# Seven score banks, used as trips of three and four banks in place of two, two and three

**Profile.** The page is one execution under the profiler, slowest core; times in us unless marked ns, Lnnn a source line. Parts: engine busy times, 40 slices in busy tenths (PEclk is TensorE's granted clock), DMA queues, the critical chain, the costliest instruction groups (busy, mean ns, idle before and its releaser), DMA issues. The chain is left out here.

```text
span 4063.9 us, 60981 instructions
## 1 busy us (share of the span) xinstructions
PE 3533.9 (87%) x22104; PEld 1291.1 (32%) x22104; DVE 1016.3 (25%) x2078; ACT 3056.4 (75%) x3002; POOL 299.4 (7%) x201
## 2 busy tenths in 40 slices
PE   6599999999999999999974696699999998996297
PEld 3222222222222222222223463323233232234154
DVE  6600000000000000000026434412324123136642
ACT  3399999999999999999951112499898998992011
POOL 3300000000000000000010342000000000001043
PEclk9799999999999999999987898799899998998599
DMA  5710003000120003000021344712212122014133
GB/s 175 206 28 14 14 13 61 14 14 8 35 46 8 14 14 65 9 14 14 10 73 62 93 104 147 232 22 51 50 34 54 28 43 58 14 28 136 38 100 71
DMA packets 154759, 225.13 MB, mean 55 GB/s; under 512 B 23312, under 2 KB 97680, under 8 KB 152208
## 3 DMA queue, kind: packets, MB, share of 16 engines
q1 hardware_dynamic: 142160, 204.19, 18.2%
q0 software_dynamic: 12288, 16.79, 2.5%
HBM read 127.30 MB, written 76.55 MB: 50 GB/s over the span
## 5 line engine op out<-in xcount | busy, mean ns | idle before, releaser
L836 ACT ACTIVATE a_probs<-a_scores 128x1024 f32<-128x1024 f32 (+1 forms) x1756 | 1861.6, 1469 | 35.4 <-PE a_scores L816 35.1
L796 PE MATMUL a_sums<-a_probs,a_values 128*32 128x512 f32 x8192 | 1102.5, 611 | 6.4 <-ACT a_probs L836 3.1
L836 ACT ACTIVATE b_probs<-b_scores 128x1024 f32<-128x1024 f32 (+1 forms) x908 | 967.6, 1308 | 53.5 <-DVE b_scores L872 27.5
L816 PE MATMUL a_scores<-a_q_split,a_k_split 50*128 50x512 f32 x4096 | 871.6, 462 | 80.2 <-ACT a_probs L836 41.5
L816 PEld LDWEIGHTS a_scores<-a_q_split,a_k_split 50*128 50x128 f32 x4096 | 376.2, 187 | 1026.9 <-ACT a_probs L836 857.9
L796 PE MATMUL b_sums<-b_probs,b_values 128*32 128x512 f32 (+3 forms) x4608 | 582.9, 586 | 4.0 <-ACT b_probs L836 2.0
L816 PE MATMUL b_scores<-b_q_split,b_k_split 50*128 50x512 f32 (+3 forms) x2304 | 467.9, 446 | 92.9 <-ACT b_probs L836 43.2
L858 DVE COPY a_out_sb<-a_sums 128x512 f32<-128x512 f32 x32 | 22.1, 692 | 1764.0 <-PE a_sums L796 1764.0
L816 PEld LDWEIGHTS b_scores<-b_q_split,b_k_split 50*128 50x128 f32 x2304 | 216.8, 190 | 570.1 <-ACT b_probs L836 434.6
L872 DVE TENSOR_TENSOR b_scores<-b_scores,b_band 128x256 f32<-128x256 f32 (+2 forms) x560 | 181.7, 398 | 687.8 <-PE b_scores L816 686.9
L796 PEld LDWEIGHTS a_sums<-a_probs,a_values 128*32 128x32 f32 x8192 | 161.7, 108 | 355.6 <-issue 333.6
(11 more groups left out here) (317 smaller groups left out, 2033.4 us busy)
## 6 DMA issues: line engine op xcount, KB each, us to landing
qk_parts<-a_part SPq DMA_DIRECT2D x64, 256.0 KB, 4.0
qk_parts<-b_part SPq DMA_DIRECT2D x64, 256.0 KB, 3.9
a_k_split<-qk_parts SPq DMA_DIRECT2D x96, 128.0 KB, 4.3
a_w<-in_w SPq DMA_DIRECT2D x24, 512.0 KB, 5.1
b_k_split<-qk_parts SPq DMA_DIRECT2D x96, 128.0 KB, 4.3
b_w<-in_w SPq DMA_DIRECT2D x24, 512.0 KB, 4.6
a_X<-in_x SPq DMA_DIRECT2D x16, 512.0 KB, 7.8
values<-a_v SPq DMA_DIRECT2D x8, 1024.0 KB, 4.4
```

Source lines behind the costliest of these rows:

```text
L796: last = nc.tensor.matmul(sums[h * 2 * HD:(h + 1) * 2 * HD, lo:lo + w], values[:, k, h * 2 * HD:(h + 1) * 2 * HD], probs[trip % PROBS][:, ...
L816: last = nc.tensor.matmul(scores[t % DEPTH][:, at:at + w], k_split[head_rows(h, ROWS), h // 2, k * P:(k + 1) * P], q_split[head_rows(h, RO ...
L836: nc.scalar.activation(probs[t % PROBS][:, 0:n * QW], scores[t % DEPTH][:, 0:n * QW], ACT.Exp).then_inc(exp_done, 1)
```

**Timings so far.**

- time, median of 3 runs: 4067.51 us (4050.78 to 4070.44)
- profiled execution, own time: 4065.7 us
- profiled execution, span: 4063.9 us
- TensorE (PE) busy: 3533.9 us, 87%
- ScalarE (ACT) busy: 3056.4 us, 75%
- VectorE (DVE) busy: 1016.3 us, 25%
- exponentials of layer a (L836): 1756, 1861.6 us busy
- exponentials of layer b (L836): 908, 967.6 us busy

**Task.**

```python
x = x + attn_a(layernorm(x))   # 16 heads of 16, rotary q and k, no mask
x = x + ffn(layernorm(x))      # 8 experts, each takes its top 512 tokens
x = x + attn_b(layernorm(x))   # 16 heads of 16, causal, learned relative bias up to distance 128
x = x + ffn(layernorm(x))

# attn_a, per head:
dot = einsum('bhqd,bhkd->bhqk', q, k) / sqrt(16)
out = einsum('bhqk,bhkd->bhqd', softmax(dot), v)
```

**Patch.** The score buffers become two, of three and of four banks, in place of three, of two, two and three; all seven banks stay in use. `DEPTH` follows, and with it how far the values trail the scores. The number of `probs` buffers stays at six, now of three and four banks.

```diff
-TRIPS = (2, 2, 3)
+TRIPS = (3, 4)
 DEPTH = len(TRIPS)
-PROBS = 2 * DEPTH
+PROBS = 3 * DEPTH
```

**After the run.** The kernel now needs 1.6% more time.

With trips of three and four banks the kernel takes 4132.07 us (median of four executions, 4126.22 to 4134.6) against 4068.93 us before (median of four executions on the same occasion): a ratio of 1.0164, 95% interval 1.0133 to 1.0194, so 63 us slower. The profiled execution has a span of 4130.6 us, against 4063.9.

The account below looks back on a forecast made before the run. ScalarE was taken to set the pace in both attention stages. Saved instructions, far stretches of layers a and b, and diagonals summed −60 + 44 + 18 + 40 = about +42 us, giving 4108 us, between 4030 and 4175 us.

Parts of the forecast that it names:

- Saved exponentials: Both layers' attention stages: 888 fewer ScalarE instructions, at about 0.068 us each, give back 60 us.
- TensorE in the far stretches: Away from diagonals, two buffers leave TensorE too little slack; ScalarE misses about 0.3 us per 28 banks: +44 us layer a, +18 layer b.
- estimate of 0.2 to 0.3 us from an exponential to TensorE: Score buffers: delay from an exponential to TensorE, estimated at 0.2 to 0.3 us, used for ScalarE's 0.3 us per 28 banks.
- The diagonals: Layer b's 32 diagonals: scores, band, exponential take 2.0 us a trip against 1.57, about 1.3 us a diagonal, +40 us.

**Why the prediction was right, and which of its terms were not.**

The prediction was 4108 us, between 4030 and 4175, slower most likely; measured were 4132 us, 63 us slower. The direction and the main mechanism held. The main cause of the outcome is in layer b: with two score buffers the time that a buffer needs for scores and band (the bias that VectorE adds near the diagonals) is no longer hidden behind other exponentials. ScalarE's waits at and behind the diagonals rose from 61.4 to 103.1 us. With the band left out of both kernels trips of three and four banks were only 11.8 us slower in place of 63, and these waits rose only from 24.4 to 33.1 us.

- **Saved exponentials.** It said: 888 instructions fewer at 0.068 us return 60 us. They return 44 us, at 0.050 us each. This is the first step that failed: it put all of layer a's time beyond the streaming down to instructions, since ScalarE was seen to wait only 20.2 us between 250 and 2020 us. Consecutive records overlap, and in the same window the distances from start to start hold 47.5 us of waits, so 27 us lay inside the busy time.
- **TensorE in the far stretches.** It said: with two buffers ScalarE misses 0.3 us per 28 banks, +44 us in layer a and +18 us in layer b. 28 banks of layer a take 12.76 us where ScalarE alone needs 12.35, but before they had already missed 0.16 (12.71 and 12.55), which the prediction put at nothing. The added waits are 36 us in layer a and 18 in layer b. With layer a's value matmuls shortened to 256 of 512 columns, in a stretch at the full clock, 28 banks took 12.35 us: there it was TensorE's load. The estimate of 0.2 to 0.3 us from an exponential to TensorE, on which the 0.3 us rest, is too large: scores that waited began 0.05 us after the exponential's end (2823.32 and 2823.37). Layer a came out 5 us longer (predicted +4), and with the change in layer a alone the kernel took 4072.7 us against 4069.6. That this sum fits is luck in part: gain and loss were both set too high (40 and 44 us, measured 29 and 36).
- **The diagonals.** It said: 2.0 us a trip in place of 1.57, 1.3 us at each of 32 diagonals, +40 us. At one diagonal the exponentials of two trips took 2.29 and 2.64 us from start to start. Measured +41.7 us, but as 1.7 us on average at each of the six diagonals inside a group (24 in all), while the last of a group had 0.4 us more in all four groups together. That the sum fits so well is partly luck, and it moves with the border of a diagonal (+47.6 with one more trip counted behind each).
- **What was left out.** The rule that places VectorE's reciprocals counts in trips. With fewer, larger trips it moved one reciprocal of a group to the group's last trip; stores, a copy and the next group's band then came one after the other, and the start of the next group 12.1 us after the last exponential in place of 6.7. With that reciprocal back at an earlier trip alone the kernel took 4115.7 us in place of 4132.1, and was 54 us slower than the kernel before on the same occasion in place of 63. The prediction left this out. It (13.6 us of waits at the changes of group and 6.1 us at the end of the kernel in the traces) and the smaller gain (16 us) are why +42 became +63; TensorE's smaller term in layer a (8 us less) takes a part of it back.

Not settled: in layer b's far stretches the added 18 us were not taken apart by a run of their own (without the band in both kernels 10.8 us were added there), and the number of buffers was not separated from the number of banks in flight. Two buffers of two banks took 4230.8 us, which rules out only that large trips are to blame.

**What to carry to other kernels.**

Before trading buffers for longer instructions, set two numbers beside each other: what an instruction costs (from start to start, without waits), and the longest path that refills one buffer. If the refill (here scores and band, 3.05 us) is longer than the work left in the other buffers (here one exponential of 1.45 us), a round can lose about the difference: at the diagonal shown it took 4.93 us (1.88 of exponential, 3.05 of refill) where ScalarE alone needs 3.09 for its two exponentials. And search a kernel for rules that count in the unit that is changed: a distance "in trips" grows with the trip.

**What the hardware showed unexpectedly.**

- Less work on TensorE made the kernel slower. With layer a's value matmuls on 256 columns in place of 512 it took 4396.5 us with trips of two, two and three banks and 4539.9 us with three and four. The granted clock came and went (0.50 at 300 to 340 us, 1.00 at 348 to 371 us, where TensorE was busy for 18.36 of 23 us). With the whole value work it holds the full clock through nearly all of layer a. At half the clock 28 banks took 15.97 and 16.26 us in place of 12.7. The Trainium skill, page "TensorE: Matmul & The Clock Gate", section A second HAM failure mode: psum-queue depth-cycling, describes for a bf16 kernel the clock swinging when TensorE idles briefly and often between groups of matmuls as it cycles through PSUM banks; this trace agrees, with a clock of five or six tenths in most slices of layer a and no idle time of TensorE longer than 1.04 us in the full-clock stretch.
- An exponential's record is longer than the engine's time for it: three banks are recorded with 1758 ns on average before and 1463 ns after, while without waits the next exponential starts after 1330 ns. So a share of busy time near 100% doesn't show that an engine never waited.
